# Starting attention after one 512-token unit, with the other units made inside the attention stage

## The chip, the cores and the metric

The kernel runs on one core of one Trainium2 chip. The metric is device time in microseconds for one launch. TensorE (PE), VectorE (DVE), ScalarE (ACT), GpSimd (POOL) and SyncE (SP, which here only issues DMA transfers) run their own instruction streams and meet through semaphores. Each engine's stream runs in program order, and so does each engine's queue of DMA issues.

## The reference

One layer over 2 x 2048 tokens of width 256, 16 attention heads of width 16, 1024 keys, 8 experts:

```python
h = (U * s @ Vt)[x]                                 # U is 25000 x 64
n = layernorm(h)
q = relu(n @ Wq.T + bq); k = relu(keys @ Wk.T + bk); v = relu(values @ Wv.T + bv)
a = softmax(q_h @ k_h.T / 4) @ v_h                  # per head
a = transpose(a, (0, 1, 3, 2)).reshape(n.shape)
h = h + a + n
m = layernorm(h); logits = m @ wg                   # top-1 routing, capacity 512
h = h + gate * (m_dispatched @ W[e].T + b[e])
```

Everything is f32 at the interface. The scores are made to f32 accuracy from three bf16 pieces of q and k.

## The kernel before

**Stage 1, projections.** The 4096 tokens are four groups of 1024 (`NTG`, 8 tiles of 128). For each group GpSimd gathers rows of U (L420), PE turns them (L532), ACT scales them by s (L766), PE multiplies by Vt (L538), DVE takes row statistics (L901 to L907), ACT writes the normalized rows (L773), PE turns them (L499), ACT keeps the turned rows (L722), PE multiplies by Wq (L510), and ACT writes q twice, in f32 (L748) and as its first bf16 piece (L749). DVE makes the other two pieces (`split`, L894 to L896) and adds the residual (L914). Keys and values pass through the same two PSUM banks (6 and 7, `ORDER`), v by `project_v` (L521, L522). The pieces go to DRAM (`store_q`, L246, 12 transfers a group) and come back per block (`load_q`, L255, 12 transfers).

**Stage 2, attention.** There are 32 blocks (`NBLK`): one batch, one group of four heads (`HG`), 512 queries (`SB`); the four query slices of a batch follow each other inside a head group. A block has 8 steps (`TT`), each over 128 keys. Maxima run 11 steps ahead of scores (`AHEAD`): `maximum` (L580) makes 128 x 512 scores of the first piece in banks 4 to 6, DVE reduces them (L933), and when a block's 32 are done DVE negates (L940), GpSimd splits the maximum into two bf16 rows (L435, L437), DVE turns them (L946), and SP writes them into `qst` (`load_m`, L265, 8 transfers). There the maximum is a row of the second score matmul, against a row of ones in `kst`. PE waits for `m_loaded` at the head of a block. In a step PE does a half of `maximum`, `score` twice (L594, banks 0 and 1, then 2 and 3), the other half of `maximum`, and `pv` of the step before (L604, bank 7). ACT takes one exp per score pair (L802), and at step 1 copies the finished block out of bank 7 (`keep_acc`, L810), from which SP stores it (L286).

**Order.** PE's stream does all of stage 1, then 22 calls of `maximum` (44 units), then `block_pe(0)`, and so on. SP's stream has `store_q(0)`, `store_q(1)`, `load_q` of blocks 0 to 2, `store_q(2)`, `store_q(3)`, `load_m(0)`; then `block_sp(i)`: `store_acc(i - 1)`, `load_q(i + 3)`, `load_m(i + 1)`.

**Stage 3.** From the last blocks on: residual, second layernorm, routing, scatter to experts, expert matmuls, scatter to the output.

## Time and profile before

| | |
|---|---|
| three runs | 1020.47, 1030.59, 1031.9 us (median 1030.59) |
| profiled execution | 1029.15 us; its span 1027.4 us, so 1.75 us lie around the span |
| mean granted TensorE clock | 0.902 |
| busy over the span | PE 84%, PEld 33%, DVE 79%, ACT 59%, POOL 15% |
| chain that ended last | PE 48%, DVE 15%, SP's queue 14%, DMA 9%, issue 6%, ACT 4%, POOL 3% |

PE busy is TensorE with matmuls in flight, PEld is weight loading beside it. The granted clock is a share of full speed; TensorE has two levels, 1.2 GHz (0.5) and 2.4 GHz (1.0). An f32 matmul stands in the trace as two records. SPq is SP issuing a transfer.

### The profile page before, as it was taken

How to read it: one execution, taken by the hardware profiler on the slowest of the kernel's cores; microseconds unless marked ns; L12 is line 12 of the kernel's file. 1: busy time of each engine (PE TensorE's matmuls, PEld its weight loads, DVE VectorE, ACT ScalarE, POOL GpSimd, SP SyncE). 2: the span in 40 equal slices, each digit the busy share in tenths (PEclk: the TensorE clock that was granted, in tenths of full speed). 3: DMA queues.
4: the chain of work that ended last, by engine and by line, in shares of the span. 5: the costliest groups of instructions: out<-in, count | busy, mean ns of one | idle time of the engine just before them, and what ended most of it. 6: DMA issues, size and time to landing. Idle time of an engine off the chain costs nothing.

```text
span 1027.4 us, 15907 instructions
## 1 busy us (share of the span) xinstructions
PE 864.0 (84%) x5884; PEld 335.3 (33%) x5884; DVE 816.2 (79%) x1590; ACT 609.7 (59%) x713; POOL 154.4 (15%) x198
## 2 busy tenths in 40 slices
PE   4878879999999999999999999999999948725671
PEld 3544431222222222222222222222222204624561
DVE  2355569899999999999999999999999968762252
ACT  0555530777777777777777777777777743221220
POOL 7800000000000000000000000000000073345163
PEclk9886785999999999999999999999999976755797
DMA  4149136111212111111101101110114674694681
GB/s 136 21 98 146 27 83 153 40 58 52 68 48 66 55 67 49 60 59 49 48 27 48 32 27 28 42 38 27 27 43 73 98 102 116 164 260 154 208 269 57
DMA packets 66047, 82.80 MB, mean 81 GB/s; under 512 B 17032, under 2 KB 45514, under 8 KB 65972
## 3 DMA queue, kind: packets, MB, share of 16 engines
q1 hardware_dynamic: 58548, 59.93, 24.8%
q0 software_dynamic: 7424, 21.89, 6.0%
q8 instruction: 45, 0.74, 0.3%
q14 instruction: 30, 0.25, 0.1%
HBM read 39.96 MB, written 41.75 MB: 80 GB/s over the span
## 4 chain that ended last, share of the span: by engine, by line
PE 48%; DVE 15%; SPq 14%; DMA 9%; issue 6%; ACT 4%; POOL 3%; POOLq 0%; DVEq 0%; ACTq 0%
PE ps L604 15%; PE ps L594 13%; PE ps L580 11%; SPq L265 10%; DVE mx L933 7%; DMA qst<-mrow 4%; PE ps L538 2%; SPq L246 2%; SPq L255 1%; PE ps L510 1%; PE ps L648 1%; DMA res_area<-in_L_ffn_b 1%; ACT probs_area L773 1%; PE ps L499 1%; POOL out_h L472 1%
## 5 line engine op out<-in xcount | busy, mean ns | idle before, releaser
L933 DVE TENSOR_REDUCE mx<-ps 128x1 f32<-128x512 f32 x1024 | 636.3, 683 | 32.5 <-PE ps L580 32.1
L802 ACT ACTIVATE probs_area<-ps 128x1024 f32<-128x1024 f32 x512 | 496.2, 1021 | 217.7 <-PE ps L594 215.8
L604 PE MATMUL ps<-probs_area,vaug 128*32 128x512 f32 x2048 | 274.5, 608 | 0.6 <-ACT probs_area L802 0.6
L594 PE MATMUL ps<-qst,kst 64*128 64x512 bf16 (+1 forms) x2048 | 269.1, 381 | 0.8 <-DMA qst<-mrow 0.6
L580 PE MATMUL ps<-kst,qst 64*128 64x512 bf16 x1024 | 238.9, 395 | 34.2 <-DMA qst<-mrow 28.3
L580 PEld LDWEIGHTS ps<-kst,qst 64*128 64x128 bf16 x1024 | 73.6, 93 | 343.5 <-DVE mx L933 230.4
L594 PEld LDWEIGHTS ps<-qst,kst 64*128 64x128 bf16 (+1 forms) x2048 | 100.0, 95 | 101.6 <-ACT probs_area L802 9.2
L435 POOL CAST mpc<-nmx 128x16 bf16<-128x16 f32 x32 | 6.2, 193 | 748.0 <-DVE nmx L940 748.0
L604 PEld LDWEIGHTS ps<-probs_area,vaug 128*32 128x32 f32 x2048 | 40.4, 108 | 62.9 <-issue 60.3
L901 DVE BATCH_NORM_STATS2 stats<-ps 128x6 f32<-128x256 f32 x32 | 11.0, 418 | 48.7 <-PE ps L538 48.7
L510 PE MATMUL ps<-probs_area,early 128*128 128x512 f32 x80 | 37.1, 618 | 5.4 <-ACT probs_area L722 5.4
L711 PE MATMUL ps<-res_area,vaug 128*128 128x256 f32 x128 | 32.0, 407 | 5.8 <-ACT vaug L866 5.8
L472 POOL DMA_INDIRECT out_h<-res_area,oidx x32 | 31.5, 985 | 35.2 <-DVEq L1122 26.5
L722 ACT ACTIVATE probs_area<-ps 128x512 f32<-128x512 f32 x20 | 18.2, 1010 | 30.8 <-PE ps L499 30.8
L866 ACT ACTIVATE vaug<-ps 128x512 f32<-128x512 f32 x16 | 8.8, 594 | 39.5 <-PE ps L703 39.5
L420 POOL DMA_INDIRECT pay_area<-in_L_tok_U,idx x32 | 30.7, 959 | 9.7 <-issue 9.7
L711 PEld LDWEIGHTS ps<-res_area,vaug 128*128 128x128 f32 x128 | 25.3, 203 | 11.4 <-ACT vaug L866 7.9
L538 PE MATMUL ps<-vt,early 64*128 64x256 f32 x64 | 25.3, 576 | 4.2 <-ACT early L766 4.2
L1111 DVE TENSOR_TENSOR res_area<-ps,res_area 128x512 f32<-128x512 f32 x16 | 11.1, 692 | 21.9 <-PE ps L711 21.9
L814 ACT ACTIVATE ex<-lg 128x64 f32<-128x64 f32 x4 | 1.0, 256 | 41.8 <-DVE lg L1038 41.8
L648 PE MATMUL ps<-wgs,vaug 128*128 128x8 f32 x128 | 22.9, 321 | 1.6 <-ACT vaug L841 1.6
L648 PEld LDWEIGHTS ps<-wgs,vaug 128*128 128x128 f32 x128 | 22.6, 277 | 3.1 <-ACT vaug L841 2.2
(139 smaller groups left out, 527.2 us busy)
## 6 DMA issues: line engine op xcount, KB each, us to landing
qst<-q_dram SPq DMA_DIRECT2D x384, 32.0 KB, 1.8
xd_dram<-pay_area POOLq DMA_DIRECT2D x16, 514.0 KB, 3.5
a_dram<-acc SPq DMA_DIRECT2D x32, 256.0 KB, 2.1
pay_area<-xd_dram SPq DMA_DIRECT2D x4, 1028.0 KB, 5.7
...
qst<-mrow SPq DMA_DIRECT2D x256, 1.0 KB
early<-a_dram SPq DMA_DIRECT2D x32, 128.0 KB, 6.9
...
```

The lines of the kernel that those rows point to most:

```text
L265: sp.dma_start(rows[:, :, q, :], mrow[32 * q + 16 * c:32 * q + 16 * c + 16, :]).then_inc(sm["m_loaded"], 16)
L420: pool.indirect_dma_start(gemb[:, g, j], None, U, bass.IndirectOffsetOnAxis(ap=idx[:, g * J + j:g * J + j + 1], axis=0)).then_inc(sm[f"row ...
L472: pool.indirect_dma_start(out, bass.IndirectOffsetOnAxis(ap=oidx[:, par, n:n + 1], axis=0), y_out[:, par, n], None, bounds_check=B * S - 1 ...
L510: mm = pe.matmul(ps[:, 6 + n % 2, :], wT[:, w, k, c * P:(c + 1) * P], yT_v[:, k, half * 512:(half + 1) * 512], start=(k == 0), stop=(k == 1))
L538: mm = pe.matmul(ps[:, 2 + j // 2, (j % 2) * H:(j % 2 + 1) * H], uT[:, j * P:(j + 1) * P], vt[:, :], start=True, stop=True)
L580: pe.matmul(ps[:, MAX_BANK + u % NMAX, :], qst[p0:p0 + ROWS[0], m % 4, 0, j, st * P:(st + 1) * P], kst[p0:p0 + ROWS[0], 0, hj, half * 512: ...
L594: mm = pe.matmul(ps[:, EXP_BANK + 2 * j + a, :], kst[p0:p1, r, hj, t * P:(t + 1) * P], qst[p0:p1, i % 4, r, j, :], start=(r == 0), stop=(r ...
L604: mm = pe.matmul(ps[32 * j:32 * j + 32, PV_BANK, :], vaug[:, hg, (t * HG + j) * 32:(t * HG + j) * 32 + 32], probs[:, 2 * (t % RING) + j // ...
L648: mm = pe.matmul(ps[:, TURN_BANK[g][0], j * E:(j + 1) * E], y2T[g][:, k, j * P:(j + 1) * P], wgs[:, k, :], start=(k == 0), stop=(k == 1))
L711: mm = pe.matmul(o, xe_T[half][:, k, n * P:(n + 1) * P], we_now[:, half, k * H:(k + 1) * H], start=(k == 0), stop=(k == 1))
L802: act.activation(probs[:, 2 * (t % RING) + j, :], ps[:, EXP_BANK + 2 * j:EXP_BANK + 2 * j + 2, :].rearrange("p b n -> p (b n)"), ACT.Exp, ...
L933: dve.tensor_reduce(mx[:, m % 2, col, half:half + 1], ps[:, MAX_BANK + u % NMAX, :], AX.X, ALU.max).then_inc(sm["max_done"], 1)
```

## The change

- The tokens are cut into eight units of 512 (four tiles, `UB`). Unit u is query slice u % 4 of batch u // 4, so block 0 needs unit 0 only.
- PSUM banks 0 to 3 are two slots of two banks, given out by one list, `SEQ`, in which the units' steps and the score pairs of all blocks stand in order. `open_slot` waits until the slot two places back has been emptied. For a unit the steps are T (turn the gathered rows), E (multiply by Vt), R (turn the rows scaled by 1/std), Q (project).
- q is made without normalizing rows of width 256: Vt is centred over its 256 columns and multiplied by Wq once, into a table `m2` of 64 rows (`fold_table`). Q is then `m2` times the scaled gathered rows, 64 deep instead of 256. Sums and sums of squares of rows come from ACT (`accum_out` of `keep_embedded` and `square_rows`, the latter an extra pass of 4 x 256 columns); the residual rows are finished by GpSimd (`scale_residual`) in blocks 6 to 9 and 16 to 19.
- PE's stage 1 is keys, unit 0 through Q, unit 1 through E, and values. Unit 1's R and Q, and units 2 and 3, are issued among the first 22 calls of `maximum`. Units 4 to 7 get T and E in steps 1 and 5 of blocks 4 to 7, the squares in block 8, R and Q in steps 1 and 5 of blocks 10 to 13.
- The pieces of unit 0 and of the first half of k are split by DVE, the others by GpSimd, whose stream stands in the diff. SP stores and loads per unit: 3 transfers to store a unit's q, 6 instead of 12 to load a block's. `store_k(0)`, `load_k(0)` and `load_q(0)` are first on SP; unit 0's q is stored from ACT's queue.
- `qst` and `kst` interleave pieces (row 4 x + r is piece r of dimension x); the second score matmul is 64 rows deep instead of 34, its spare rows zero in `qst`.
- `load_m` has 4 transfers instead of 8; `negate` and `turn_max` come one unit earlier (after units 0 and 2 of the next block instead of 1 and 3).
- Blocks are stored in pairs, and `keep_acc` writes its 512 columns 32 bytes apart.
- Weights and biases load from ACT's queue, keys come second on SP, and an exp on one column is put first on ACT. Gathers of units 4 to 7 move behind `split_max` 2 to 5.

The diff, cut to its core:

```diff
+NPAIR = NBLK // 2
+NU = B * NSB
+UB = 4
+LATE = 4
+BATCHES = ((0,), (1,), (2, 3), (4, 5, 6, 7))
...
+for i in range(NBLK):
+    for t in range(TT):
+        SEQ += [("S", i, t, 0), ("S", i, t, 1)]
+        if LATE <= i < LATE + 4:
+            SEQ += {1: [f"T{i}"], 5: [f"E{i}"]}.get(t, [])
+        if LATE + 6 <= i < LATE + 10:
+            SEQ += {1: [f"R{i - 6}"], 5: [f"Q{i - 6}"]}.get(t, [])
+SLOT = {name: n for n, name in enumerate(SEQ)}
...
+            def load_m(i):
+                sp.wait_ge(sm["mrow_ready"], i + 1)
+                rows = qst[MAX_ROW:P:32, i % 4, 1].rearrange("x j (t q s) -> x (j t) q s", q=4, s=32)
+                for q in range(4):
+                    sp.dma_start(rows[:, :, q, :], mrow[32 * q:32 * q + 32, :]).then_inc(sm["m_loaded"], 16)
+            store_k(0, 0)
+            store_k(0, 1)
+            sp.wait_ge(sm["k_stored0"], 32)
+            for r in range(4):
+                load_k(0, 0, r)
+            sp.wait_ge(sm["q_stored0"], 32)
+            load_q(0, 0)
+            store_k(0, 2)
+            sp.wait_ge(sm["q_rest_stored0"], 16)
+            sp.wait_ge(sm["k_stored0"], 48)
+            sp.wait_ge(sm["kones_set"], 1)
+            for r in range(2):
+                load_k(0, 1, r)
+            sp.wait_ge(sm["qzero_set"], 1)
+            load_q(0, 1)
             for r in range(3):
-                sp.dma_start(k_dram[r].rearrange("(c p) t -> p c t", p=P), pieces[0][:, r]).then_inc(sm["pieces_stored"], 16)
-            sp.wait_ge(sm["pieces_stored"], 48)
+                store_q(1, r)
+            sp.wait_ge(sm["q_stored1"], 48)
+            load_q(1, 0)
...
-                    sp.wait_ge(sm["q_loaded"], 192 * (i + 3))
-                    load_q(i + 3)
+                    sp.wait_ge(sm["slot_ready"], SLOT["S", i, 0, 0])
+                    if unit_of(i + 3):
+                        sp.wait_ge(sm[f"q_stored{unit_of(i + 3)}"], 48)
+                    load_q(i + 3, 0)
+                    load_q(i + 3, 1)
                 if more:
                     load_m(i + 1)
                     if mid:
...
+            def split(v, pc, slot, ready):
+                pool.wait_ge(sm["slot_done"], SLOT[slot] + 1)
+                pc_chain.link(pool.tensor_tensor(v, v, pc[:, 0], ALU.subtract))
+                pool.tensor_copy(pc[:, 1], v).then_inc(sm[ready], 1)
+            def split_rest(v, pc, ready, count):
+                pool.wait_ge(sm[ready], count)
+                pool.tensor_tensor(pc[:, 2], v, pc[:, 1], ALU.subtract).then_inc(sm[ready], 1)
+            def split_q(u):
+                split(q32[u % 2], qp[u % 2], f"Q{u}", "q_split")
...
-            for m in range(NBLK):
+            split_q(1)
+            split(k32[1], kp[1], "K1", "k_split1")
+            split_rest(k32[1], kp[1], "k_split1", 1)
+            split_max(0)
+            scale_tokens(2)
+            scale_tokens(3)
+            split_q(2)
+            split_max(1)
+            split_q(3)
+            pool.wait_ge(sm["zset"], 1)
+            for m in range(2, NBLK):
                 split_max(m)
-                if m < ZERO_PARTS:
+                if m < 6:
...
+            def open_slot(name):
+                n = SLOT[name]
+                if n >= 2:
+                    pe.wait_ge(sm["slot_done"], n - 1)
+                return 2 * (n % 2)
...
+            def project_q(u):
+                pe.wait_ge(sm["slot_done"], SLOT[f"R{u}"] + 1)
+                b0 = open_slot(f"Q{u}")
+                for c in range(KC):
+                    for a in range(2):
+                        mm = pe.matmul(ps[:, b0 + a, c * 256:(c + 1) * 256], m2[64 * a:64 * a + R, c * P:(c + 1) * P],
+                                       usT[u % 2][64 * a:64 * a + R, :], start=True, stop=True)
+                mm.then_inc(sm["slot_ready"], 1)
...
+            turn_weight(0, 5, "wq_loaded")
+            turn_table()
+            pe.wait_ge(sm["vt_loaded"], 64)
             embed(0)
-            pe.wait_ge(sm["keys_loaded"], 16)
-            turn_rows(0, keys_in)
-            project(0, 1)
+            pe.wait_ge(sm["wT_kept"], 1)
+            pe.wait_ge(sm["slot_done"], SLOT["KT1"] + 1)
+            project_k(0)
+            fold_table()
+            turn_scaled(0)
+            turn_weight(2, 6, "wv_loaded")
+            turn_tokens(1)
+            pe.wait_ge(sm["m2_kept"], 1)
+            project_q(0)
+            embed(1)
+            project_k(1)
             pe.wait_ge(sm["values_loaded"], 16)
-            turn_rows(VALUES, values_in)
-            pe.wait_ge(sm["c_loaded"], 4 * 16)
+            turn_rows("VT0", values_in, 0)
+            turn_rows("VT1", values_in, 1)
+            pe.wait_ge(sm["slot_done"], SLOT["VT1"] + 1)
+            pe.wait_ge(sm["wT_kept"], 3)
+            pe.wait_ge(sm["c_loaded"], 64)
...
+                            project_q(i - 6)
             for n in range(2 * AHEAD):
                 maximum(n)
+                if n == 1:
+                    turn_scaled(1)
+                if n == 2:
+                    turn_tokens(2)
+                if n == 3:
+                    project_q(1)
+                if n == 4:
+                    turn_tokens(3)
+                if n == 6:
+                    embed(2)
+                if n == 7:
+                    embed(3)
+                if n == 19:
+                    turn_scaled(2)
+                if n == 20:
+                    turn_scaled(3)
+                if n == 21:
+                    project_q(2)
+                    project_q(3)
             for i in range(NBLK - 1):
                 block_pe(i)
...
+            def keep_q(u):
+                src = slot_banks(f"Q{u}").rearrange("p (a c s) -> p c a s", a=2, c=KC)
+                if u == 2:
+                    act.wait_ge(sm["q_stored0"], 32)
+                    act.wait_ge(sm["q_rest_stored0"], 16)
+                if u > 2:
+                    act.wait_ge(sm[f"q_stored{u - 2}"], 48)
+                for c in range(KC):
+                    act.activation(qp[u % 2][:, 0, c * SB:(c + 1) * SB].rearrange("p (a s) -> p a s", a=2), src[:, c],
+                                   ACT.Relu, bias=bq[:, c:c + 1])
+                for c in range(KC):
+                    ins = act.activation(q32[u % 2][:, c * SB:(c + 1) * SB].rearrange("p (a s) -> p a s", a=2), src[:, c],
+                                         ACT.Relu, bias=bq[:, c:c + 1])
+                ins.then_inc(sm["slot_done"], 1)
...
+                p, h = i // 2, i % 2
+                if p >= 2 and h == 0:
+                    act.wait_ge(sm["acc_stored"], 16 * (p - 1))
+                dst = acc[:, p % 2].rearrange("x (p h j r) -> x h r j p", h=2, j=2, r=2)[:, h]
+                act.activation(dst, ps[:, PV_BANK, :].rearrange("x (r j p) -> x r j p", r=2, j=2), ACT.Copy
+                               ).then_inc(sm["acc_ready"], 1)
...
                         negate(m - 1)
-                    if m and v == 3:
+                    if m and v == 2:
                         turn_max(m - 1)
+                    if m == 0 and v == 20:
+                        negate_means(2)
+                    if m == 0 and 26 <= v < 31:
+                        next(steps2)
+                    if m == LATE + 5 and v == 12:
...
```

## Rows read from the trace of the kernel before

**Rows 1.** windows: first work, maxima ahead, attention; columns: stretch, us, PE, PEld, DVE, ACT, POOL, PEclk, DMA, GB/s

```profile
0.00:146.00 146.00, 108.84 (x332) 65.28 (x333) 66.38 (x153) 68.87 (x113) 40.01 (x48) 0.85 0.42 87
146.00:176.50 30.50, 25.20 (x44) 4.26 (x44) 29.48 (x48) 0.00 (x0) 1.03 (x3) 0.51 0.55 137
176.50:822.20 645.70, 617.80 (x4894) 184.68 (x4896) 614.16 (x1044) 489.55 (x520) 19.91 (x75) 0.99 0.18 49
```

**Rows 2.** timeline around the first maximum, the q stores and the first exp

```profile
146.03 0.76 PE L580 MATMUL ps<-kst,qst 64*128 64x512 bf16 x3 [1.06 <-DMA qst<-q_dram]
...
161.38 7.77 SPq L246 DMA_DIRECT2D q_dram<-early  x12
...
178.09 1.94 ACT L802 ACTIVATE probs_area<-ps 128x1024 f32<-128x1024 f32 x2 [32.42 <-PE ps L594]
```

**Rows 3.** waits of 220 to 780 us, block turns: us in total, times, longest

```profile
PE ps L580 <- DMA qst<-mrow: 24.2, 27, 1.2
```

**Rows 4.** timeline around one block turn at 530 us

```profile
530.27 4.28 SPq L265 DMA_DIRECT2D qst<-mrow  x8
...
535.62 0.39 PE L580 MATMUL ps<-kst,qst 64*128 64x512 bf16 x2 [0.88 <-DMA qst<-mrow]
...
538.31 0.60 ACT L810 ACTIVATE acc<-ps 128x512 f32<-128x512 f32 x1
...
540.60 0.39 PE L580 MATMUL ps<-kst,qst 64*128 64x512 bf16 x2
```

**Rows 5.** groups by line and shape, 0 to 146 us: busy us, mean ns

```profile
L420 POOL DMA_INDIRECT pay_area<-in_L_tok_U,idx x32 | 30.7, 959 | 9.7 <-issue 9.7
...
L722 ACT ACTIVATE probs_area<-ps 128x512 f32<-128x512 f32 x20 | 18.2, 1010 | 30.8 <-PE ps L499 30.8
...
L510 PE MATMUL ps<-probs_area,early 128*128 128x512 f32 x80 | 37.1, 618 | 5.4 <-ACT probs_area L722 5.4
...
L521 PE MATMUL ps<-early,qst 128*128 128x256 f32 x32 | 10.3, 452 | 8.2 <-ACT pay_area L749 5.5 <-ACT early L749 2.7
...
L522 PE MATMUL ps<-bv,ones 1*128 1x256 f32 x16 | 6.6, 497 | 0.0
...
L773 ACT ACTIVATE probs_area<-ps,nmr,rstd 128x256 f32<-128x256 f32 x32 | 15.0, 589 | 0.0
...
L894 DVE TENSOR_TENSOR probs_area<-probs_area,early 128x2048 f32<-128x2048 f32 x3 | 6.9, 2292 | 9.6 <-ACT early L749 9.5
...
L722 ACT ACTIVATE qst<-ps 128x512 f32<-128x512 f32 x4 | 2.4, 597 | 1.2 <-PE ps L499 1.1
```

**Rows 6.** timeline, the 16 embedding matmul records of two token groups

```profile
19.58 7.19 PE L538 MATMUL ps<-vt,early 64*128 64x256 f32 x16 [1.84 <-ACT early L766]
...
47.57 3.72 PE L538 MATMUL ps<-vt,early 64*128 64x256 f32 x16 [0.77 <-ACT early L766]
```

**Rows 7.** window of 4 us in which the granted clock is low, columns as in Rows 1

```profile
72.00:76.00 4.00, 3.23 (x9) 2.53 (x9) 0.00 (x0) 0.68 (x1) 0.00 (x0) 0.50 1.09 127
```

**Rows 8.** timeline, the back-to-back reductions ahead of block 0

```profile
148.94 20.42 DVE L933 TENSOR_REDUCE mx<-ps 128x1 f32<-128x512 f32 x34
```

**Rows 9.** DMA issues: count, KB each, median us to landing

```profile
qst<-q_dram SPq DMA_DIRECT2D x384, 32.0 KB, 1.8
...
q_dram<-early SPq DMA_DIRECT2D x24, 128.0 KB, 2.4
...
probs_area<-in_L_attn_keys SPq DMA_DIRECT2D x1, 1024.0 KB, 7.3
```

**Rows 10.** timeline, VectorE beside a large GpSimd operation

```profile
838.02 4.49 POOL L443 TENSOR_TENSOR early<-early,vaug 128x2048 f32<-128x2048 f32 x1 [5.68 <-DMA vaug<-rd_dram]
...
838.04 4.50 DVE L885 TENSOR_TENSOR rt<-rstd 128x8 f32<-128x8 f32 x1
...
853.62 4.54 POOL L443 TENSOR_TENSOR early<-early 128x2048 f32<-128x2048 f32 x1 [6.51 <-DMA early<-rd_dram]
...
853.93 0.69 DVE L1027 COPY vaug<-ps 128x512 f32<-128x512 f32 x1 [0.16 <-PE ps L640]
```

More of the change, by code:

```diff
@@ L36 @@
 KPIECES = ((0, 1, 0, 1), (2, 0))
-ROWS = (64, 34)
-MAX_ROW = 32
+MAX_ROW = 2
 AHEAD = 11
@@ L259, in load_m @@
             def load_m(i):
                 sp.wait_ge(sm["mrow_ready"], i + 1)
-                for c in range(2):
-                    rows = qst[MAX_ROW + c:P:64, i % 4, 1].rearrange("a j (t q s) -> a (j t) q s", q=4, s=32)
-                    for q in range(4):
-                        sp.dma_start(rows[:, :, q, :], mrow[32 * q + 16 * c:32 * q + 16 * c + 16, :]
-                                     ).then_inc(sm["m_loaded"], 16)
-            store_q(0)
-            store_q(1)
-            for g in range(2):
-                sp.wait_ge(sm[f"q_stored{g}"], 12 * 16)
@@ new lines, in _ @@
+            sp.wait_ge(sm["kones_set"], 1)
[3 more added lines that the diff above has]
+            load_q(0, 1)
+            for r in range(3):
+                store_q(1, r)
+            sp.wait_ge(sm["q_stored1"], 48)
+            load_q(1, 0)
+            load_q(1, 1)
+            load_m(0)
+            for r in range(3):
+                store_k(1, r)
+            for r in range(3):
+                store_q(2, r)
+            sp.wait_ge(sm["q_stored2"], 48)
@@ new lines, in _, with store_acc @@
+            load_q(2, 0)
+            load_q(2, 1)
+            sp.wait_ge(sm["k_stored1"], 48)
+            sp.wait_ge(sm["k0_loaded"], 64)
+            sp.wait_ge(sm["k1_loaded"], 32)
+            for n in range(2):
+                for r in range(len(KPIECES[n])):
+                    load_k(1, n, r)
+            for r in range(3):
+                store_q(3, r)
+            def store_acc(p):
+                sp.wait_ge(sm["acc_ready"], 2 * p + 2)
+                sp.dma_start(a_dram[p], acc[:, p % 2]).then_inc(sm["acc_stored"], 16)
@@ L298, in block_sp @@
                         mid()
+                if 12 <= i < 16:
+                    for r in range(3):
+                        store_q(i - 8, r)
                 if end:
@@ new lines, in fold_table @@
+            def fold_table():
+                pe.wait_ge(sm["vtcT_kept"], 1)
+                pe.wait_ge(sm["wT_kept"], 2)
+                for k in range(KC):
+                    mm = pe.matmul(ps[:, 7, 256:512], vtcT[:, k, :], wT[:, 0, k, :], start=(k == 0), stop=(k == 1))
+                mm.then_inc(sm["m2_ready"], 1)
+            pe.wait_ge(sm["ident_made"], 1)
+            turn_weight(1, 4, "wk_loaded")
+            pe.wait_ge(sm["keys_loaded"], 16)
+            turn_rows("KT0", keys_in, 0)
@@ new lines, in _ @@
+            keep_embedded(0)
+            square_rows(0)
+            act.wait_ge(sm["c_loaded"], 64)
+            keep_k(0)
+            keep_turned("R0", usT[0])
+            keep_turned("T1", uT[1])
+            keep_q(0)
+            store_q0(0)
+            keep_embedded(1)
+            store_q0(1)
+            keep_k(1)
+            store_q0(2)
+            keep_rows("VT0", vT[:, 0])
+            square_rows(1)
+            keep_rows("VT1", vT[:, 1])
+            act.wait_ge(sm["vones_set"], 1)
@@ new lines, in scale_tokens, with split @@
+            def scale_tokens(u):
+                dve.wait_ge(sm["rstd_ready_e"], u + 1)
+                for x in range(UB):
+                    g, j, _ = tile_of(u, x)
+                    col = UB * u + x
+                    ins = dve.tensor_scalar(us[u % 4][:, x], gemb[:, g, j], rse[:, col:col + 1], None, ALU.mult)
+                ins.then_inc(sm["us_made"], 1)
+            def split(v, pc, slot, ready):
+                dve.wait_ge(sm["slot_done"], SLOT[slot] + 1)
+                early_chain.link(dve.tensor_tensor(v, v, pc[:, 0], ALU.subtract))
+                dve.tensor_copy(pc[:, 1], v).then_inc(sm[ready], 1)
@@ new lines, in split_rest @@
+            def split_rest(v, pc, ready):
+                dve.wait_ge(sm[ready], 1)
+                dve.tensor_tensor(pc[:, 2], v, pc[:, 1], ALU.subtract).then_inc(sm[ready], 1)
+            keep_weight(1, 4, 1)
+            center_table()
+            keep_weight(0, 5, 2)
+            keep_table()
+            negate_means(0)
+            dve.memset(vaug[:, :, :], 1.0).then_inc(sm["vones_set"], 1)
+            for _ in row_scales(0):
+                pass
+            scale_tokens(0)
+            dve.wait_ge(sm["m2_ready"], 1)
@@ L928, in unit @@
+            dve.tensor_copy(m2, ps[:, 7, 256:512]).then_inc(sm["m2_kept"], 1)
+            split(k32[0], kp[0], "K0", "k_split0")
+            keep_weight(2, 6, 3)
+            split(q32[0], qp[0], "Q0", "q_split")
+            negate_means(1)
+            split_rest(k32[0], kp[0], "k_split0")
+            split_rest(q32[0], qp[0], "q_split")
+            dve.memset(zeros, 0.0).then_inc(sm["zset"], 1)
+            for _ in row_scales(1):
+                pass
+            scale_tokens(1)
             def unit(u):
```

667 lines of the change are left out of this document (366 added, 301 removed).

## The prediction

> **What bounds the kernel now.** I read the windows by stage first. Up to 146 us no block of attention runs and no engine is full; from 146 to 176.5 DVE is busy 29.5 of 30.5 us with maxima and PE waits for it; from 176.5 to 822.2 PE is busy 617.8 of 645.7 us, DVE 614.2, ACT 489.6 [rows 1]. So the kernel is a start, a stage bound by PE with DVE right behind it, and a tail of 1027.4 - 822.2 = 205.2 us. Next, the start: the first maximum waits for a q load at 146.03, SP is still issuing stores of the last group's q at 161.38 to 169.2, ahead of `load_m(0)`, and the first exp is at 178.09 [rows 2]. Last, the list of waits inside attention: 27 block turns of 220 to 780 us cost PE 24.2 us while the rows of the maximum land, 0.90 each [rows 3]. In the timeline of one turn SP's 8 transfers take 4.28 us from 530.27, the last has landed when PE goes on at 535.62, and two steps later PE is at 540.60: 4.98 / 2 = 2.49 us a step [rows 4]. Eight steps are 19.9 us, which with 0.95 of wait and 0.08 at the turn is the period of 20.93.
>
> Sums are made against the profiled execution (span 1027.4, time 1029.15), which is 1.4 us under the median.
>
> **The start: when is the first maximum?** The first price is PE's own stream, since the first `maximum` stands behind all of its stage 1.
> - Unit 0. Its four gathers end at 3.3 + 4 x 1.26 = 8.3 ((30.7 + 9.7) / 32 per gather [rows 5]) and land about 10 to 11. Keys are issued at 1.3 and land 7.3 later, 8.6 [rows 9]. Turning the keys is 16 transposes, 3.7 us; T0 at 12.9, E0 done at 16 (at half clock; the same group of 16 records took 7.19 us once and 3.72 once [rows 6]; with two row halves side by side 4 matmuls are 1.7 or 0.9 us). ACT keeps four tiles (15.0 / 32 = 0.47 each [rows 5]) to 18.0 and squares them to 20.4. DVE's memset of `vaug` (L875, 3.47 us in the list of groups) stands between and ends at 21.8; 13 linked small operations, 0.2 us each in the timeline, end at 24.4, R0 is kept at 26, Q0 is out at 29.2, kept (4 x 0.6 [rows 5]) at 31.8.
> - Unit 0's path to DRAM and back: split 1.15 + 0.62 (half of L894's 2.29 [rows 5] and half of the cast), store 0.6 + 2.4, load 4 x 0.45 + 1.8 [rows 9]: q and k would be in `qst` and `kst` at about 41.
> - But PE still has K1, VT0, VT1 and `project_v`. K1 is 8 records of 0.46 [rows 5] = 3.7 (twice that at half clock), its slot free at 31.8; K1, VT0, the squares of unit 1 and VT1 alternate with ACT until 42 to 45.5. `project_v` is all 8 tiles: 10.3 + 6.6 = 16.9 us before [rows 5], of which about 13.6 at full clock. That ends at 56 to 65; I take 58. Loads at 41 are hidden behind it.
>
> **From the first maximum to the first exp.** DVE's floor is 20.42 / 34 = 0.60 us a unit [rows 8]. Block 0's turn needs unit 32 and q of block 1 by then: R1, Q1, kept at 58 + 8.5; then GpSimd's split: its 2048-wide operation takes 4.5 [rows 10], so 2.25 for 1024; the cast has no row at this width, between DVE's 0.6 and the 2.25 of the two-input operation, I take 1.7; together 6.2. Store and load add 7.6: q of block 1 at 80.5, unit 32 at 81 (19.8 of units, about 1 waiting for E3's sums, 2.7 of `row_scales`). Negate, split, turn, 4 transfers and 1.5 landing: `load_m(0)` at 88. PE by then has 11 more units, R2, R3 (waiting for GpSimd's `scale_tokens`), Q2, Q3, and ACT has 2 x 2.4 of keeping them ahead of the first exp, since slots are emptied in the order of `SEQ`. First exp: 58 + 39 = **97 instead of 178.1, -81** (bounds -68 and -92). What is left of the token work stands in later blocks and is priced below.
>
> **Turn 0 to 1, a new wait: +11.** `load_m(1)` is queued on SP behind `store_k(1)`, `store_q(2)`, `load_q(2)`, `load_k(1)`, `store_q(3)` and `load_q(3)`. GpSimd makes `split_q(3)` only after `split_max(1)`, which needs unit 64, in step 5 of block 0 (about 110). Then 6.2 of split, 0.6 + 2.4 store, 2.8 of issuing `load_q(3)`, 3.1 of `load_m(1)`: about 126, where block 1 could begin at 97 + 20 = 117. 9.5 us, and 1.5 for a granted clock that falls in such a pause (it stands at 0.50 in parts of the start [rows 7], and two cold steps each cost about 1 us). Behind this wait on PE stand all scores; ACT and DVE run dry. Bounds 2 and 16.
>
> **Turns 1 to 31: -28.5.** Four transfers instead of eight take four issues of 0.535 off, 2.1 us, and one unit earlier is 0.62 more; 2.7 against a wait of 0.95. The cover left is 1.8 us, and the transfers are twice as large (2 KB): the wait goes even if each issue takes 0.8. DVE is next: 32 x 0.60 + 0.4 = 19.6 under 19.98. So 30 x 0.95; bounds 24 and 30.
>
> **`keep_acc` writes with a stride: +8.** 16 of L722's 20 writes into `probs_area` have this same 32-byte step: (18.2 - 4 x 0.6) / 16 = 0.99 us, against 0.60 for the contiguous ones [rows 5]; the copy of a block takes 0.60 now [rows 4]. In step 1 ACT then has 2.04 + 0.99 of a 2.49 step, begins at the end of `pv`, and its second exp is some 0.25 late for a slot. 31 x 0.25; bounds 0 and 14.
>
> **Units 4 to 7 inside blocks 4 to 13: +28.6.** ACT has 0.45 us to spare in a step and the second exp of a step is 0.26 early; PE has nothing to spare. Per unit: T and R are two transposes and 0.4 of ACT, 0.3 each. E is 0.95 on PE plus 1.9 on ACT, of which about 0.7 is hidden: 2.15. The squares are ACT's alone, 1.9 - 0.7 = 1.2. Q is 0.95 on PE and 2.4 on ACT, which starts 0.5 after it ran dry: 2.7. Sum 6.65, times 4 = 26.6; `row_scales(3)` on DVE has 13 operations of 0.2 in a block where DVE has 0.1 a step to spare, +2. Bounds 14 (only PE's part) and 38 (nothing hidden). The transfers (3 stores after `load_m` in blocks 12 to 15), the gathers and GpSimd's splits and residual rows have whole periods of 20 us to themselves: nothing. The 64-row score matmul streams the same 512 columns as the 34-row one: nothing.
>
> **GpSimd beside DVE.** A small two-input DVE operation started beside a large GpSimd one took 4.50 us and ended with it, while a copy from PSUM kept its 0.69 beside another [rows 10]. The maxima's reductions read PSUM and have one input, so I leave them at 0.60; `row_scales(2)` can be held by the split of k, which hides behind the wait for block 1's q. The Trainium skill, SBUF — State Buffer, "SBUF: two separate sides", says the same of the pair of ports that the two share: the one that starts first holds it for its whole instruction, and among DVE's operations only those with two SBUF inputs or in a two-port mode ask for it. [...]
>
> **The tail:** the same operations; pairs make fewer, longer rows to load and a last store of 512 KB, hidden behind the reciprocal. 0, bounds -3 and +5.
>
> **Sum.** 1027.4 - 81 + 11 - 28.5 + 8 + 28.6 = 965.5 of span, + 1.75 = **967 us**. Ends of the single bounds taken at once give 920 and 1010; together they seldom fall on one side, so this case's own range is 947 to 985.
>
> **Rivals.**
> - *Better hidden (0.2).* Units 4 to 7 cost only PE's part (-14.6), the strided copy nothing (-8), the first turn 4 (-7): 967 - 29.6 = 937. For it: ACT is busy 489.6 of 645.7 us [rows 1]. Against: slots pass in order, so ACT's average spare time can't be gathered up.
> - *Longer start (0.15).* PE stays at half clock through K1, V and the first 22 calls (it did for one group of matmuls and not the other [rows 6]): +7 in V, +4 in K1, +6 with Q1 to Q3: 984. If GpSimd's splits take longer too, 995.
> - *The shorter `load_m` doesn't do it (0.05).* If the landing of the larger transfers grows by 1.8 us or more, the wait stays: 967 + 28.5 = 995.
> - *Reductions held by GpSimd (0.05).* GpSimd gets 8 x 6.2 of splits, 32 x 0.6 of residual rows: 69 us. If DVE stood still for all of it, and DVE is the next bound, 967 + 55 to 69 = 1022 to 1036: no change. Against it is the copy at 0.69 [rows 10].
> - *Slower (0.02).* The clock falls in the pauses of blocks 4 to 13 and stays down. A step at half clock takes up to 2 x 2.49; 62 us of gain are used up after 25 such steps, three blocks; ten blocks would give up to 967 + 199 = 1166. Against it: attention is granted 0.99 with 31 pauses of 0.9 us [rows 1, 3].
> - The rest, 0.53, is the forecast.
>
> **The numbers.** 937 and 984 to 995 belong in a range that leaves out 2 in 10: 935 to 993. Faster by over 1% (about what three runs of this kernel can tell from no change): all but the last two rivals, of which the held reductions end within 1%: 0.93, 0.05, 0.02.
>
> **What would show it.** First `maximum` at 55 to 65 with q and k loaded 15 us before; first exp near 97; a pause of PE of some 9 us before block 1 that ends on `qst<-mrow`; no `qst<-mrow` wait at later turns, a period near 20.2 in blocks 16 to 30; the copy of a block at 1.0 us; blocks 4 to 7 longer by 2.5, 10 to 13 by 3 to 5 us. Wrong if the k load (1 MB into every fourth row) ends after 58, if ACT's queue of work delays K1 and V beyond 65, or if reductions beside GpSimd are longer than 0.60.

## The result and the profile after

The changed kernel takes 982.62 us (median of 4 runs, 981.07 to 985.44), the kernel before 1031.24 in the same comparison (4 runs, 1020.47 to 1035.95): a ratio of 0.9565, 95% interval 0.9487 to 0.9643, 4.35% faster. The profiled execution of the changed kernel took 981.07 us, its span is 979.3. The forecast was 967 in a range of 935 to 993: its direction and its range held, its middle is 15.6 us low. With spans, 61.9 us were forecast to go, and 1027.4 - 979.3 = 48.1 went.

First the windows by stage, as in [rows 1], but with attention up to the last exps (there it ends at 822.2, inside block 30): first work, maxima ahead of attention, attention, and the rest.

```profile
0.00:66.50 66.50, 48.24 (x147) 28.17 (x147) 21.66 (x55) 22.28 (x55) 21.37 (x30) 0.77 0.35 107
66.50:104.50 38.00, 28.61 (x100) 11.74 (x97) 32.13 (x62) 16.96 (x52) 16.14 (x17) 0.63 0.17 59
104.50:827.50 723.00, 666.13 (x5186) 201.54 (x5186) 652.35 (x1156) 545.38 (x632) 119.30 (x174) 0.96 0.23 62
827.50:979.30 151.80, 80.39 (x400) 68.64 (x396) 69.85 (x247) 31.75 (x58) 65.50 (x64) 0.69 0.61 190
```

The start is 104.5 us instead of 176.5. From first exp to last, attention takes 723.7 us instead of 696.1; its granted clock is 0.96 here and 0.99 in [rows 1], in part because it now has pauses and in part because this window reaches further. The timeline has the first maximum, the first exp, and one turn from 499.68 us, which answer to [rows 2] and [rows 4]:

```profile
66.56 5.03 DVE L1231 TENSOR_REDUCE mx<-ps 128x1 f32<-128x512 f32 x8 [22.59 <-PE ps L752]
...
104.69 1.07 ACT L1040 ACTIVATE probs_area<-ps 128x1024 f32<-128x1024 f32 x1
...
499.68 1.08 SPq L299 DMA_DIRECT2D qst<-mrow  x2
...
506.14 1.10 ACT L1048 ACTIVATE acc<-ps 128x512 f32<-128x512 f32 x1
```

From 444 to 724 us (blocks 14 to 27) the list of PE's waits is empty, where [rows 3] had 24.2 us in the 27 turns of 220 to 780 us. The most telling measure is the length of a block, from its first exp (`exps`, L1040; L802 before) to that of the next, for block 31 to its last exp:

```
block    before   after        block    before   after
0         23.02   34.03        12        20.94   30.78
1         20.94   21.42        13        20.94   30.76
2         20.94   19.99        14 to 27  20.94   19.99
3         21.30   19.99        28        20.92   20.69
4 to 7    20.94   22.33        29        22.79   22.10
8         20.94   23.25        30        19.05   18.36
9         20.94   23.76        31        44.71   43.06
10, 11    20.94   23.19
```

The difference adds up from it. First exp: 104.69 - 178.09 = -73.4. Block 0: +11.0. Blocks 1 to 27 at 19.99 instead of 20.94: 27 x -0.95 = -25.7, and block 1 is 1.4 over. Blocks 4 to 13 over 19.99: 4 x 2.34 + 3.26 + 3.77 + 2 x 3.20 + 10.79 + 10.77 = +44.4. Blocks 28 to 31: -3.3. From the last exp to the end 150.9 instead of 153.2: -2.3, which says little, as this stretch takes 150.5 to 154.3 in the runs below. Sum -47.9 of the 48.1; the rest is rounding and the 21.30 of block 3.

Three places differ from the forecast by much: the start, blocks 12 and 13, and the copy of a block (experiment 6). The new wait at turn 0 to 1 came as forecast and is shown with them.

**The start.** PE's rows from 41 to 67 us, by line (V's product and its bias), and the windows around it:

```profile
L648 PE MATMUL ps<-pay_area,probs_area 128*128 128x256 f32 x32 | 15.7, 641 | 2.7 <-ACT probs_area L938 2.7
L649 PE MATMUL ps<-bv,ones 1*128 1x256 f32 x16 | 9.7, 706 | 0.0
...
36.00:40.00 4.00, 1.69 (x14) 1.21 (x12) 1.37 (x2) 4.00 (x8) 0.00 (x0) 1.00 0.51 170
40.00:44.00 4.00, 2.30 (x7) 1.27 (x7) 2.78 (x17) 1.65 (x5) 0.00 (x0) 0.86 0.31 101
44.00:72.00 28.00, 27.64 (x64) 14.40 (x64) 4.97 (x8) 3.37 (x10) 0.00 (x0) 0.50 0.07 23
```

`project_v` begins at 41.7 and ends at 65.9: 24.2 us for its 8 tiles, where the forecast had 13.6. The granted clock fell to the lower of its levels, 1.2 GHz, about 1 us after V began, behind 8 us in which PE was busy 4.0, and it stood there from 44 to 72 us although PE was busy 27.64 of these 28.

**Turn 0 to 1** (timeline of SP and PE):

```profile
110.23 5.37 SPq L290 DMA_DIRECT2D qst<-q_dram  x6
115.70 3.82 SPq L274 DMA_DIRECT2D kst<-k_dram  x6
119.57 6.89 SPq L280 DMA_DIRECT2D q_dram<-early  x3
121.22 0.20 DVE L1244 STREAM_TRANSPOSE mrow<-mpc 128x32 bf16<-128x32 bf16 x1
128.28 5.45 SPq L290 DMA_DIRECT2D qst<-q_dram  x6
133.77 2.33 SPq L299 DMA_DIRECT2D qst<-mrow  x4
...
137.22 0.61 PE L752 MATMUL ps<-kst,qst 64*128 64x512 bf16 x2 [10.70 <-DMA qst<-mrow]
```

The rows of the maximum are ready at 121.4 (L1244), but SP issues `load_m(1)` at 133.77, behind `store_q(3)` and `load_q(3)`, and PE stands still for 10.7 us. `store_q(3)` itself stands on SP from 119.57 to 126.46, since GpSimd's last piece of q of unit 3 is done only at 126.07.

**Blocks 12 and 13** (timeline around block 12's projection of q):

```profile
397.32 2.31 SPq L299 DMA_DIRECT2D qst<-mrow  x4
399.67 1.50 SPq L280 DMA_DIRECT2D q_dram<-early  x3
403.52 1.26 ACT L987 ACTIVATE early<-ps,bq 128x512 bf16<-128x512 f32 x2 [5.95 <-DMA q_dram<-early]
404.68 1.27 ACT L990 ACTIVATE early<-ps,bq 128x512 f32<-128x512 f32 x2
...
406.00 1.03 PE L764 MATMUL ps<-qst,kst 64*128 64x512 bf16 x4 [6.96 <-ACT early L990]
```

ACT can't keep q of unit 6 before q of unit 4 has left the same buffer (`qp[u % 2]`), and SP issues that store only after this block's `load_m`, at 399.67, though GpSimd ended its last piece (L500, 2.13 us from 376.62) at 378.8, 21 us earlier. Behind ACT's wait on its engine stand all exps, so PE waits 6.96 us for a slot. Once more in block 13. The window of block 12:

```profile
382.80:413.60 30.80, 23.84 (x172) 7.06 (x170) 20.27 (x35) 19.11 (x22) 6.15 (x6) 0.83 0.22 76
```

PE stands still for 6.96 us in it, and it is busy 23.84 where the same block without the long wait (experiment 1, below) has it busy 21.32: the granted clock is 0.83 instead of 1.00. So of the 7.6 us that block 12 takes more than block 10, 5.1 are wait and 2.5 are work at the lower clock.

### The profile page after: what moved, and what is told of

Its sections match the earlier page's. It is cut to its first block, busy times and chain, and to the rows that moved or that the text cites. A ratio compares the mean times of both kernels' runs of the same rounds, so it can differ in the third digit from the quotient of the medians.

```text
span 979.3 us, 15627 instructions
## 1 busy us (share of the span) xinstructions
PE 823.4 (84%) x5826; PEld 310.1 (32%) x5826; DVE 776.0 (79%) x1519; ACT 616.4 (63%) x794; POOL 222.3 (23%) x284
## 4 chain that ended last, share of the span: by engine, by line
PE 60%; DVE 10%; DMA 4%; ACT 4%; issue 4%; POOL 2%; SPq 1%; POOLq 0%; DVEq 0%; ACTq 0%
PE ps L774 23%; PE ps L764 19%; PE ps L752 14%; DVE mx L1231 2%; ACT probs_area L1040 1%; DMA res_area<-in_L_ffn_b 1%; PE ps L913 1%; DVE stats L1309 1%; POOL out_h L601 1%; ACT pay_area L974 1%; DMA q_dram<-early 1%; PE ps L842 1%; DMA vaug<-rd_dram 1%; DVE rt L1133 1%; DVE rt L1135 1%
## 5 line engine op out<-in xcount | busy, mean ns | idle before, releaser
L1040 ACT ACTIVATE probs_area<-ps 128x1024 f32<-128x1024 f32 x512 | 498.4, 1028 | 158.8 <-PE ps L764 158.7
L764 PE MATMUL ps<-qst,kst 64*128 64x512 bf16 x2048 | 272.9, 384 | 26.7 <-ACT early L990 20.4
L774 PE MATMUL ps<-probs_area,vaug 128*32 128x512 f32 x2048 | 277.8, 615 | 1.3 <-ACT acc L1048 0.7
L752 PE MATMUL ps<-kst,qst 64*128 64x512 bf16 x1024 | 235.8, 396 | 21.3 <-DMA qst<-mrow 10.7
L764 PEld LDWEIGHTS ps<-qst,kst 64*128 64x128 bf16 x2048 | 96.4, 96 | 135.1 <-ACT early L990 23.3
L1048 ACT ACTIVATE acc<-ps 128x512 f32<-128x512 f32 x32 | 35.3, 1103 | 2.9 <-PE ps L774 2.9
L913 PEld LDWEIGHTS ps<-res_area,vaug 128*128 128x128 f32 x128 | 26.3, 211 | 11.8 <-ACT vaug L1117 7.9
L494 POOL TENSOR_TENSOR early<-early 128x1024 f32<-128x1024 f32 x7 | 14.9, 2126 | 51.0 <-ACT early L990 51.0
L591 POOL DMA_INDIRECT xd_dram<-pay_area,sidx x16 | 18.2, 1141 | 28.2 <-DVE sidx L1378 23.9
L850 PE MATMUL ps<-wgs,vaug 128*128 128x8 f32 x128 | 20.6, 303 | 1.9 <-ACT vaug L1092 1.9
L987 ACT ACTIVATE early<-ps,bq 128x512 bf16<-128x512 f32 x16 | 10.1, 686 | 19.0 <-DMA q_dram<-early 11.9
L858 PE MATMUL ps<-cnt,upper 128*128 128x8 f32 x8 | 2.2, 346 | 23.4 <-DVE cnt L1360 23.4
```

The costliest lines, as they stand in the source:

```text
L494: pc_chain.link(pool.tensor_tensor(v, v, pc[:, 0], ALU.subtract))
L591: pool.indirect_dma_start(xd_dram, bass.IndirectOffsetOnAxis(ap=sidx[:, g, j:j + 1], axis=0), pay[g][:, j], None, bounds_check=E * CAP - 1 ...
L752: pe.matmul(ps[:, MAX_BANK + u % NMAX, :], qst[p0:p0 + 64, m % 4, 0, j, st * P:(st + 1) * P], kst[p0:p0 + 64, 0, hj, half * 512:(half + 1) ...
L764: mm = pe.matmul(ps[:, b0 + a, :], kst[p0:p0 + 64, r, hj, t * P:(t + 1) * P], qst[p0:p0 + 64, i % 4, r, j, :], start=(r == 0), stop=(r == 1))
L774: mm = pe.matmul(ps[32 * j:32 * j + 32, PV_BANK, :], vaug[:, hg, (t * HG + j) * 32:(t * HG + j) * 32 + 32], probs[:, 2 * (t % RING) + j // ...
L850: mm = pe.matmul(ps[:, TURN_BANK[g][0], j * E:(j + 1) * E], y2T[g][:, k, j * P:(j + 1) * P], wgs[:, k, :], start=(k == 0), stop=(k == 1))
```

## The experiments

Every run is of one profiled execution unless rounds are named; the kernel before took 1032.0 to 1033.2 us beside them. A whole span is a poor measure of a small edit here: in the six runs that leave the start alone the first exp comes at 105.99 to 107.24 us, not at 104.69, and the stretch behind the last exp takes 150.5 to 154.0. What an edit does is therefore read from the lengths of its blocks.

**1. The stores of q earlier.**

```
 def block_sp(i, ...):
     if i and i % 2 == 0: store_acc(i // 2 - 1)
+    if 12 <= i < 16:
+        for r in range(3): store_q(i - 8, r)
     ... load_q(i + 3), load_m(i + 1) ...
-    if 12 <= i < 16:
-        for r in range(3): store_q(i - 8, r)
```

> The changed kernel with one move on SP: in blocks 12 to 15 the three stores of a unit's q stand first in the block's transfers, before the load of q and the rows of the maximum. In the changed kernel blocks 12 and 13 take 30.8 us from first exp to first exp, blocks 10 and 11, with the same R and Q work, 23.2, and ACT waits 6 us in each of 12 and 13 for a q store before it may overwrite the buffer of the unit two before. Theory A (the stores are issued too late for the buffer that Q of units 6 and 7 reuses): blocks 12 and 13 fall to 23.2 each, the span by 15 us, from 979.3 to 964. Theory B (the two blocks are long because of what GpSimd or PE does in them): they stay at 30 or more, the span at 979.

Measured: 969.18 us, span 967.5, 11.8 less. Blocks 12 and 13 fall from 30.78 and 30.76 to 23.19 and 24.73, 13.6 us together; the first exp came 1.9 later. PE's longest wait of 384 to 432 us is 1.9, where it was 7.0. The cost of blocks 12 and 13 was the place of three transfers in SP's stream (theory A). Block 13 keeps 1.5 more than block 12, and the windows of the two say where: PE waits as long in both (1.88 and 1.87 us), but the clock is 0.93 in block 13. Why it falls there is open; in experiment 9 it is block 12 that takes 24.74 at 0.93, and block 13 takes 23.19.

```profile
384.60:407.80 23.20, 21.32 (x174) 6.80 (x171) 20.16 (x35) 19.01 (x23) 6.16 (x6) 1.00 0.39 134
407.80:432.50 24.70, 22.83 (x172) 6.93 (x170) 20.22 (x35) 18.98 (x22) 6.16 (x6) 0.93 0.11 37
```

**2. The rows of the first turn ahead.**

```
 load_q(2, 0); load_q(2, 1)
+load_m(1)
 load_k(1) ...; store_q(3) ...
-block_sp(0)
+block_sp(0, more=False)      # load_q(3) alone
```

> The changed kernel with the rows of block 1's maximum written on SP right after the load of block 2's q, ahead of the loads of k's second half, the stores of unit 3 and the load of block 3's q. In the changed kernel PE stands still from about 126.4 to 137.2 before block 1 and block 0 lasts 34.0 us. Theory A (that pause is SP's order): the rows land near 125.5, block 0 falls to about 23 us and the span by 10 to 12 us, to 968; block 3's q then lands at about 138, just in time for step 5 of block 1. Theory B (the maximum itself, GpSimd's split or k's load is late): less than 3 us.

Measured: 979.47 us, span 977.7, 1.6 less. Block 0 falls from 34.03 to 22.86, as said; but block 1 rises from 21.42 to 26.02 and block 2 from 19.99 to 21.12, so the three together gain 5.4 us, which the span hides: the first exp came 2.1 later and the stretch behind the last exp took 2.8 more, neither of them touched by the edit. SP now issues `load_q(3)` and `load_q(4)` in one row of twelve transfers from 136.97 us, `load_m(2)` behind them, and PE waits 4.7 us for it. The pause of block 0 was SP's order, and half of what it gave back went into the next item of the same queue.

**3. V beside the maxima.** `project_v` is cut into 8 pieces of one tile; one follows each of the 9th to 16th calls of `maximum`; its two slots move in `SEQ` behind E3, `keep_v` on ACT behind `square_rows(3)`.

```
-project_v(0); project_v(1)
 for n in range(22):  maximum(n) ...
+    if 8 <= n < 16: project_v(n // 4 - 2, n % 4)
```

> The changed kernel with the projection of v taken out of PE's stream ahead of the first maximum and put, in eight pieces, behind the 9th to 16th of the 22 calls of the maxima ahead; ACT keeps it there. In the changed kernel v takes PE from 41.7 to 65.9, the first maximum is at 66.9 and the first exp at 104.7. Theory A (PE's order sets the first maximum): first maximum at 43; then PE has 25 us of v, 13 of maxima and 12 of units in the stretch at half clock, so the first exp comes at 93 to 98 and the span falls by 7 to 12 us. Theory B (the chain of unit 1 over GpSimd and SP, or PE's sum of work, sets the first exp): the first maximum is early but the first exp stays within 3 us of 104.7.

Measured: 964.48 us, span 962.8: 16.5 us less. PE's first maximum comes at 44.57 and the first exp at 85.22, 19.5 earlier; the stretch behind the last exp took 3.4 more (154.3), which leaves 16.5 with some tenths in the blocks. Theory A said 93 to 98 for the first exp, with 25 us of V at the lower clock in it, and was too careful. V's rows by line, and the windows:

```profile
L648 PE MATMUL ps<-pay_area,probs_area 128*128 128x256 f32 x32 | 9.0, 405 | 0.3 <-ACT res_area L964 0.3
...
L649 PE MATMUL ps<-bv,ones 1*128 1x256 f32 x16 | 5.6, 426 | 0.0
...
44.00:48.00 4.00, 2.50 (x8) 0.67 (x8) 3.79 (x14) 0.23 (x1) 0.00 (x0) 0.50 0.52 169
48.00:52.00 4.00, 3.99 (x20) 2.32 (x18) 3.69 (x7) 1.81 (x4) 0.00 (x0) 0.72 0.17 54
52.00:72.00 20.00, 19.16 (x85) 10.54 (x84) 15.65 (x37) 9.96 (x40) 10.55 (x6) 1.00 0.18 59
```

The same 48 records take 9.0 + 5.6 = 14.6 us instead of 15.7 + 9.7 = 25.4. The clock is at 0.50 here too when the maxima begin, but it is back at 2.4 GHz by 52 us, before the first piece of V. The gain is twofold: VectorE begins its reductions at 45.8 instead of 66.6, and V runs at the full clock beside them. How much is due to which can't be split by this run.

**4. Eight transfers again.**

```
-for q in range(4):
-    sp.dma_start(rows[:, :, q, :], mrow[32 * q:32 * q + 32, :])
+for c in range(2):
+    for q in range(4):
+        sp.dma_start(rows[2 * c:2 * c + 2, :, q, :], mrow[32 * q + 16 * c:32 * q + 16 * c + 16, :])
```

> The changed kernel with eight transfers of 1 KB for the rows of a maximum instead of four of 2 KB; the earlier negation and turn stay. Blocks 14 to 27 take 19.99 us in the changed kernel, 20.93 in the one before with 0.90 to 0.95 of wait for these rows. Theory A (the wait went through both parts, 2.1 us from the transfers and 0.62 from the earlier turn): the wait comes back at 0.95 - 0.62 = 0.33, blocks take 20.3, the span grows by 9 us. Theory B (the earlier turn alone did it, or the smaller transfers land sooner): 19.99 stays. Theory C (the earlier turn brought nothing): 20.9, +28 us.

Measured: 1004.38 us, span 1002.7, 23.4 more. Blocks 14 to 27 take 20.41 (three of them 21.0 to 21.2) instead of 19.99, 8.1 us together, the 9 of theory A. One turn:

```profile
510.20 4.54 SPq L300 DMA_DIRECT2D qst<-mrow  x8
...
515.81 0.39 PE L754 MATMUL ps<-kst,qst 64*128 64x512 bf16 x2 [0.54 <-DMA qst<-mrow]
```

So four transfers instead of eight take away the last 0.42 of the 0.95. That the turn one unit earlier took the other 0.53 is read from the comparison with the kernel before, which differs in other things too; it was not run alone. Blocks 0, 12 and 13 grow as well (35.34, 34.01, 34.07). In 12 and 13 the store of q stands behind `load_m` on SP, and four more issues put it off by 2.1 us; PE's wait is 10.35 us there instead of 6.96.

**5. The rows of the first turn ahead, and the second half of k last.**

```
 load_q(2, 0); load_q(2, 1)
+load_m(1)
 store_q(3) ...
-load_k(1) ...   # ahead of store_q(3) before
-block_sp(0)
+block_sp(0, more=False, end=rest_of_k)   # load_q(3), then load_k(1)
```

> load_m(1) is issued right behind load_q(2), store_q(3) and load_q(3) follow, and load_k(1) comes last. Theory A (the pause of block 0 is only SP's order, and the price of the earlier load_m in the second experiment was q of block 3 queued behind the second load of k): block 0 about 22.9 us instead of 34.0, and blocks 1 and 2 keep 21.4 and 20.0, since load_q(3) lands near 137 us and is needed near 139: 11 us less than the changed kernel. Theory B (block 1 or 2 takes the pause in any case, because GpSimd's split of q of unit 3 is what is late): block 1 stays near 26 and 2 near 21, and 4 to 5 us less, as in the second experiment.

Measured: 975.88 us, span 974.2: 5.1 less. Blocks 0 to 2 take 22.47, 24.16 and 21.71, 7.1 less together, with the first exp 2.3 later: neither theory. The wait for q is gone, but `load_m(2)` is issued at 147.02 behind `load_q(4)`, and PE waits 3.5 us for it. What then are the 1.7 us of block 2, which has no wait? The windows of blocks 1 and 2:

```profile
129.00:153.40 24.40, 20.94 (x166) 6.18 (x164) 20.63 (x37) 16.31 (x17) 4.91 (x7) 0.94 0.43 136
153.40:175.00 21.60, 21.60 (x162) 6.13 (x160) 19.61 (x35) 16.60 (x17) 4.85 (x7) 0.90 0.18 55
```

PE is busy in all of block 2, at a granted clock of 0.90. That made a new theory: a pause of PE is paid twice, once as the wait and once as some steps at half clock behind it. Experiment 9 tests it.

**6. A contiguous copy of the block.** `keep_acc` copies without the reordering (left out: the order of the attention output).

```
-dst = acc[:, p % 2].rearrange("x (p h j r) -> x h r j p", h=2, j=2, r=2)[:, h]
-act.activation(dst, ps[:, PV_BANK, :].rearrange(...), ACT.Copy)
+act.activation(acc[:, p % 2, h * SB:(h + 1) * SB], ps[:, PV_BANK, :], ACT.Copy)
```

> keep_acc copies a block's attention output without the reordering (left out: the output's order), so ScalarE writes contiguous floats. Prediction: the copy falls from 1.10 to 0.60 us and a block from 19.99 to about 19.74, 8 us in all. Rival: the copy falls to 0.60 and the block stays 19.99, since PE's eight steps of 2.49 have the slack of the score slots behind the copy; no change of the time.

Measured: 983.89 us, span 982.2. The copy falls as expected, by the groups of 400 to 800 us of this run and of the changed kernel:

```profile
L1047 ACT ACTIVATE acc<-ps 128x512 f32<-128x512 f32 x19 | 11.5, 603 | 0.5 <-PE ps L774 0.5
```

```profile
L1048 ACT ACTIVATE acc<-ps 128x512 f32<-128x512 f32 x19 | 20.9, 1100 | 0.5 <-PE ps L774 0.5
```

and blocks 14 to 27 stay at 19.98 to 19.99 but for one of 20.24. The strided copy costs ScalarE 0.50 us in a block and these blocks nothing: the rival is shown. Only blocks 8 and 9, where ScalarE and VectorE have extra work, are shorter by 0.23 and 0.26 (23.02 and 23.50).

**7. Less of ScalarE in the projection of q.** The first experiment, with one of the two f32 copies of q left out for units 4 to 7 (left out: what the low pieces of half of their q are made from).

```
 for c in range(KC):
+    if u >= 4 and c < KC - 1: continue
     ins = act.activation(q32[u % 2]..., src[:, c], ACT.Relu, bias=bq[:, c:c + 1])
```

> The first experiment with three of the four f32 copies of q left out for units 4 to 7 (their low parts are then not those of the reference), 1.8 us of ScalarE less in each of blocks 10 to 13, PE's work unchanged. If ScalarE's queue sets what a projection of q costs (the prediction: 2.7 us for 0.95 of PE and 2.4 of ScalarE), blocks 10 and 11 fall from 23.2 to about 21.4. If PE's matmuls and the order of the slots set it, they stay within 0.3 us of 23.2.

The expectation miscounted: there are two such copies a unit, not four (L990 above, x2 in 1.27 us), so the edit takes 1.27 - 0.69 = 0.58 us off ScalarE, not 1.8. Measured: 969.18 us as in the first experiment, while blocks 10, 11 and 12 fall from 23.18, 23.18 and 23.19 to 22.61, 0.57 each, and block 13 (24.73) to 22.61. The timeline of the changed kernel, then of this one:

```profile
350.88 1.14 PE L687 MATMUL ps<-early,pay_area 64*128 64x256 f32 x8
...
354.54 0.61 PE L764 MATMUL ps<-qst,kst 64*128 64x512 bf16 x4 [1.88 <-ACT early L990]
```

```profile
353.32 1.14 PE L687 MATMUL ps<-early,pay_area 64*128 64x256 f32 x8
...
356.41 0.61 PE L764 MATMUL ps<-qst,kst 64*128 64x512 bf16 x4 [1.30 <-ACT early L992]
```

All that ScalarE saves, the block saves: the projection's price is its matmuls plus ScalarE's time until the slot is empty, as the forecast had it. Block 13 also lost its 1.5 of clock, which is no part of the 0.57. The whole run does not show these 3.8 us: the stretch behind the last exp took 154.0 us here and 150.5 in the first experiment.

**8. The first, third and fifth together**, in 5 rounds.

> The three rearrangements together: stores of q of units 4 to 7 at the head of SP's block (13.6 us by itself), the rows of the first turn ahead and the second load of k last (11 us if it does what the same call's run of it alone is to show, else 4.6), V's projection in eight pieces among the maxima (19.7 before the first exp, 16.5 of span by itself). If the three are independent: a span of 935 to 941 us. If V among the maxima moves the first turn up so that block 0 waits again for the rows of its turn or for q of block 3 (GpSimd's splits being late as before): 5 to 10 us more, 941 to 951.

Measured: 942.95 us (6 runs, 941.07 to 943.74), ratio to before 0.9135 (0.9099 to 0.9171), span 939.9. What each edit did in its own stage by itself, 13.6 in blocks 12 and 13, 19.5 before the first exp and 7.1 in blocks 0 to 2, gives 979.3 - 13.6 - 19.5 - 7.1 = 939.1: the three are independent. (From their whole spans it would be 979.3 - 11.8 - 16.5 - 5.1 = 945.9.) Block 1 takes 23.82 and block 2 21.86, again with one wait of PE:

```profile
119.15 5.75 SPq L290 DMA_DIRECT2D qst<-q_dram  x6
...
122.25 0.20 DVE L1249 STREAM_TRANSPOSE mrow<-mpc 128x32 bf16<-128x32 bf16 x1
...
124.94 2.32 SPq L299 DMA_DIRECT2D qst<-mrow  x4
...
130.67 0.61 PE L755 MATMUL ps<-kst,qst 64*128 64x512 bf16 x2 [3.13 <-DMA qst<-mrow]
131.07 1.92 PE L767 MATMUL ps<-qst,kst 64*128 64x512 bf16 x8
```

Eight score matmul records behind the wait take 1.92 us, 1.41 in the next step, and 1.03 from the one after on, as ahead of the wait. This allowed a forecast for the theory of experiment 5.

**9. `load_m(2)` ahead of `load_q(4)` as well**, in 5 rounds.

```
 block_sp(0, more=False, end=rest_of_k)
+load_m(2)
+block_sp(1, more=False)
-for i in range(1, NBLK - 5):
+for i in range(2, NBLK - 5):
     block_sp(i)
```

> The three rearrangements, and load_m(2) is issued ahead of load_q(4) in block 1. In the three alone TensorE waited 3.1 us for the rows of block 2 at 130.67 us (they were ready at 122.4, SP was busy with the two pieces of load_q(4) until 124.9), block 1 took 23.82 and block 2 21.86, with a granted clock of 0.90 in block 2. Theory A (the pause is SP's order, and the 1.9 us over 19.98 in block 2 are the clock that falls in the pause): both go, block 1 20.7 or less and block 2 19.98, a median of 938 us. Rival B (the 1.9 us of block 2 are something else, as ScalarE or VectorE catching up): block 1 falls to 20.7, block 2 stays near 21.9, 940 us. Rival C (load_q(4) becomes late, and the pause moves on to block 3 or 4): no change.

Measured: 935.72 us (6 runs, 932.33 to 937.37), ratio to before 0.9071 (0.9035 to 0.9107), 9.3% faster, and 47 us under the changed kernel. Blocks 0, 1 and 2 take 21.72, 19.99 and 19.98, and PE's list of waits from 106 to 155 us is empty. Theory A: with the wait gone, block 2 is at its full speed too. In the later blocks a lower clock still costs 1.5 us once, in block 12 (24.74). The windows of blocks 1 and 2:

```profile
108.00:128.50 20.50, 20.50 (x170) 5.95 (x162) 20.48 (x36) 16.83 (x18) 4.92 (x7) 1.00 0.44 141
128.50:148.50 20.00, 20.00 (x166) 5.94 (x164) 19.98 (x35) 16.33 (x18) 4.86 (x7) 1.00 0.30 97
```

## Why the prediction came out as it did

Term by term, in us of span; the last column is what the runs show:

```
term                          forecast   measured
first exp                        -81       -73.4    V at half clock
turn 0 to 1, clock included      +11       +12.4    11.0 in block 0, 1.4 in block 1
turns, and the tail              -28.5     -31.3    -25.7, -3.3, -2.3
keep_acc                          +8         0
units 4 to 7                     +28.6     +44.4    of it 15.2 a wait not foreseen, with its clock
sum                              -61.9     -47.9
```

- **First exp.** Unit 0 went as worked out: its q was kept at 32.0 (31.8 forecast). V was the step that failed: it was priced "of which about 13.6 at full clock", took 24.2 at half clock, and ended at 65.9 instead of 58. From there, PE's first maximum, to the first exp it was 104.69 - 65.9 = 38.8 us (39 forecast). The rival of the longer start named this mechanism; it came true for V, dearer than it said (+10.6 instead of +7), and not for K1, which ran at full clock, nor for its +6 behind V. That its 984 for the whole lies beside the 982.62 is luck: its +17 stood for the start, which missed by 7.6.
- **Turn 0 to 1.** Mechanism, size (a wait of 10.7 against 9.5) and the clock's 1.5 held. Block 1 took 21.42; in experiment 9, without the pause, it took 19.99 at a granted clock of 1.00, so the 1.4 are the clock's.
- **Turns.** -0.95 a block, as forecast, no `qst<-mrow` wait; experiment 4 shows that the four transfers were needed, and that without them 0.42 of the 0.95 comes back. Blocks 28 to 31 and what follows gave 5.6, 2.8 more than the forecast had for them, less than what that stretch varies by.
- **`keep_acc`.** The copy takes 1.10 us (0.99 forecast). The row that 0.99 came from has it right, at a mean of 1010 ns over 20 records: (20 x 1.010 - 4 x 0.597) / 16 = 1.11; the forecast divided the busy time of 18.2, in which records that overlap count once. The failing step was that "its second exp is some 0.25 late for a slot": experiment 6 shows that the block is no longer for it, so the step's 2.49 us on PE cover it. The +8 was a cost put on an engine whose spare time in that step I had worked out too tightly, and the rival of better hidden work was right on this point alone.
- **Units 4 to 7.** T and E 2.34 a block (2.45 forecast), R and Q 3.20 (3.0), squares 3.26 (4.8), `row_scales` 3.77 (2), of which 1.5 is the clock: block 9 has a granted clock of 0.93 in this run, and takes 22.29 in experiment 9 at 1.00, so 2.30 is its own price. The failing step stands in one sentence: the transfers "have whole periods of 20 us to themselves: nothing". I had asked when the stored q is needed in `qst`, and not when its buffer is needed again. `keep_q(6)` waits for `q_stored4` two blocks after `keep_q(4)`, and a store behind `load_m` is only issued near that point. 2 x 7.6 = 15.2 us, two thirds of it wait and a third the lower clock behind it; experiment 1 gives back 13.6, and the 1.5 left is the lower clock of block 13.
- **Reductions beside GpSimd** keep their pace, as forecast; a small operation from SBUF does not. VectorE and GpSimd at 78 to 83 us:

```profile
78.00 2.12 POOL L500 TENSOR_TENSOR early<-early 128x1024 bf16<-128x1024 f32 x1
78.56 1.88 DVE L1231 TENSOR_REDUCE mx<-ps 128x1 f32<-128x512 f32 x3
80.08 2.12 POOL L494 TENSOR_TENSOR res_area<-res_area 128x1024 f32<-128x1024 f32 x1
80.35 1.88 DVE L1158 TENSOR_SCALAR nmean<-esum 128x8 f32<-128x8 f32 x1
```

Three reductions from PSUM take 1.88 beside the first GpSimd operation, 0.63 each. The 128x8 operation takes 1.88 alone and ends with the second; of four columns, with no GpSimd operation beside it, it took 0.17 at 34.0 us. The Trainium skill, SBUF — State Buffer, "SBUF: two separate sides", has a rule that fits: of the pair of ports that VectorE and GpSimd share, the operation that starts first holds it for its whole instruction, and the other waits. The trace agrees with that much. L1158 has a single input, so it could only be by the part of the rule on the two-port mode, and no run here shows that mode.

The errors partly cancelled, and that is luck: against the forecast the terms came out +7.6, +1.4, -2.8, -8 and +15.8, in sum +14.0. Without the two that helped it would have been +24.8, and the time 992, at the very end of the range.
